# One-hot products and chunk matmuls of the count stage, in two runs a tile or interleaved by batch

### What is the reference?

```python
def _spmm(h, src, dst, inv_deg):
    msg = h[src]
    agg = segment_sum(msg, dst, num_segments=h.shape[0])
    return agg * inv_deg[:, None]
...
for i in range(1, K_STEPS + 1):          # K_STEPS = 6, gamma = 0
    term = _spmm(term, src, dst, inv_deg) / float(i)
    out = out + term
```

### Which lines change?

`products` and `first_step` are cut into `count_batch` and `first_chunks`. From tile 1 on, batch b of tile n is followed by CHUNKS[b] chunk matmuls of tile n-1: none behind the first batch, 3 or 4 behind each other. The matmuls, their operands, their banks and the other engines' code are the same. The waits ahead of a tile's chunks now stand behind batch 1 of the next tile, where they stood behind its batch 7.

```diff
+CHUNKS = (0, 3, 3, 4, 4, 4, 4, 3)
...
-            def products(n):
-                for b, size in enumerate(BATCHES):
...
+            def count_batch(n, b):
+
+                h = 2 * b // NB
+                if b % (NB // 2) == 0:
+                    pe.wait_ge(S["oh_ready"], 2 * n + h + 1)
+                pe.wait_ge(S["batch_out"], NB * n + b + 1)
...
+            def first_chunks(n, j, c0, c1):
+
+                if c0 == 0:
+                    pe.wait_ge(S["batch_out"], 4 + NB * n + NB)
+                    pe.wait_ge(S["sum_ready"], n + 1)
+                    apart(pe)
+                for c in range(c0, c1):
...
-                ins.then_inc(S["tile_done"], 1)
...
+                if c1 == T:
+                    ins.then_inc(S["tile_done"], 1)
+
+            def first_step(n, j):
+                first_chunks(n, j, 0, T)
+
+            def count_and_step(n, j):
+
+                at = 0
+                for b in range(NB):
+                    count_batch(n, b)
+                    if CHUNKS[b]:
+                        first_chunks(n - 1, (j - 1) % R, at, at + CHUNKS[b])
+                        at += CHUNKS[b]
+
+            for b in range(NB):
+                count_batch(0, b)
+            for j in range(1, R):
                 if j == 2:
                     pe.wait_ge(S["kvbd_ready"], KC)
-                if j:
-                    first_step(j - 1, j - 1)
+                count_and_step(j, j)
             with pe.Fori(1, ROUNDS) as i:
                 for j in range(R):
-                    products(R * i + j)
-                    first_step(R * i + j - 1, (j - 1) % R)
+                    count_and_step(R * i + j, j)
```

More of the change, by code:

```diff
@@ L60 @@
 NB = len(BATCHES)
+CHUNKS = (0, 3, 3, 4, 4, 4, 4, 3)
+assert sum(CHUNKS) == T
 SAMPLES = (5, 5, 5, 5, 6)
@@ L1384, in _ @@
             pe.wait_ge(S["deg_ready"], 1)
-            def products(n):
-                for b, size in enumerate(BATCHES):
[L1389 to L1404, removed]
+            def count_batch(n, b):
[3 more added lines that the diff above has]
+                pe.wait_ge(S["batch_out"], NB * n + b + 1)
+                g = sum(BATCHES[:b]) - HALVES[0] * h
+                for s in range(BATCHES[b]):
+                    ins = mm(banks(4 + b % 4)[:, P * s:P * s + P], oh[h][:, 1, :, g + s], oh[h][:, 0, 0:P, g + s],
+                             start=True, stop=True)
+                ins.then_inc(S["batch_done"], 1)
+            def first_chunks(n, j, c0, c1):
[4 more added lines that the diff above has]
+                for c in range(c0, c1):
                     if isinstance(n, int) and n == 0:
@@ L1411, in first_step @@
                              start=(c == 0), stop=(c == T - 1))
-                ins.then_inc(S["tile_done"], 1)
-            for j in range(R):
-                products(j)
+                if c1 == T:
[12 more added lines that the diff above has]
+            for j in range(1, R):
                 if j == 2:
                     pe.wait_ge(S["kvbd_ready"], KC)
-                if j:
-                    first_step(j - 1, j - 1)
+                count_and_step(j, j)
             with pe.Fori(1, ROUNDS) as i:
                 for j in range(R):
-                    products(R * i + j)
-                    first_step(R * i + j - 1, (j - 1) % R)
+                    count_and_step(R * i + j, j)
             pe.wait_ge(S["batch_out"], 4 + NB * T)
```

### What does the profiler show before the change?

The page is one execution under the profiler, slowest core; times in us unless marked ns, Lnnn a source line. Parts: engine busy times, 40 slices in busy tenths (PEclk is TensorE's granted clock), DMA queues, the critical chain, the costliest instruction groups (busy, mean ns, idle before and its releaser), DMA issues.

```text
span 1513.5 us, 20834 instructions
## 1 busy us (share of the span) xinstructions
PE 1375.3 (91%) x6449; PEld 720.5 (48%) x6449; DVE 661.5 (44%) x1375; ACT 436.1 (29%) x813; POOL 118.7 (8%) x183
## 2 busy tenths in 40 slices
PE   3289859999999998999999999999999999938997
PEld 2135535444444455544444444444444555515675
DVE  2388786444444432222222222222222455567666
ACT  0133355334433432111111111111111222225644
POOL 1132630000000000000000000000000000003121
PEclk9689976777777789999999999999999999959999
DMA  3400021110011101122222222222222111020001
GB/s 129 131 24 1 9 85 32 32 32 29 24 32 32 31 21 53 33 74 74 75 74 74 74 74 74 74 74 74 74 74 75 63 64 57 17 63 18 18 20 30
DMA packets 42107, 80.18 MB, mean 53 GB/s; under 512 B 2350, under 2 KB 21971, under 8 KB 42074
## 3 DMA queue, kind: packets, MB, share of 16 engines
q1 hardware_dynamic: 40596, 78.01, 16.0%
q10 hardware_dynamic: 1078, 1.43, 0.3%
q0 software_dynamic: 400, 0.33, 0.1%
HBM read 59.95 MB, written 19.81 MB: 53 GB/s over the span
## 4 chain that ended last, share of the span: by engine, by line
PE 79%; DVE 7%; issue 5%; ACT 4%; SPq 3%; DMA 2%; POOL 1%; DVEq 0%; ACTq 0%; POOLq 0%
PE ps L1487 45%; PE ps L1410 13%; PE ps L1395 10%; PE ps L1600 3%; ACT big L717 2%; SPq L347 2%; PE ps L1468 2%; DMA region<-in_src 1%; PE ps L1532 1%; PE ps L1449 1%; PE ps L1582 1%; PE ps L1321 1%; PE ps L1287 1%; ACT big L722 1%; PE ps L1282 1%
## 5 line engine op out<-in xcount | busy, mean ns | idle before, releaser
L1487 PE MATMUL ps<-big,region 125*128 125x512 f16 x3125 | 678.4, 379 | 0.0
L1487 PEld LDWEIGHTS ps<-big,region 125*128 125x128 fp8e4 x3125 | 305.6, 98 | 363.5
L958 DVE SCALAR_TENSOR_TENSOR region<-ps,deg,region 125x256 f32<-125x256 f32 x125 | 60.5, 484 | 512.5 <-ACT region L609 512.5
L609 ACT ACTIVATE region<-ps,deg 125x256 f32<-125x256 f32 x150 | 71.0, 473 | 615.8 <-PE ps L1487 441.2
L1410 PE MATMUL ps<-big,region 125*128 125x512 f16 x625 | 199.0, 493 | 0.0
L1395 PE MATMUL ps<-region 128*128 128x125 f16 x625 | 147.7, 409 | 10.4 <-DVE deg L978 10.4
L1410 PEld LDWEIGHTS ps<-big,region 125*128 125x128 fp8e4 x625 | 75.7, 121 | 118.8 <-issue 80.0
L625 ACT ACTIVATE region<-ps 125x375 fp8e4<-125x375 f32 x200 | 118.8, 594 | 34.7 <-PE ps L1395 30.0
L1395 PEld LDWEIGHTS ps<-region 128*128 128x128 f16 x625 | 87.6, 140 | 66.4 <-DVE deg L978 10.5
L936 DVE TENSOR_TENSOR region<-region 128x3072 f16<-128x3072 f16 (+1 forms) x50 | 97.5, 1992 | 4.8 <-PE ps L1395 4.1
L524 POOL COPY acc<-region 125x256 f32 x25 | 10.0, 400 | 1101.9 <-ACT region L686 1101.9
(11 more groups left out here) (241 smaller groups left out, 991.3 us busy)
## 6 DMA issues: line engine op xcount, KB each, us to landing
region<-counts SPq DMA_DIRECT2D x125, 390.6 KB
counts<-region SPq DMA_DIRECT2D x25, 390.6 KB
windows<-region SPq DMA_DIRECT2D x1, 3328.0 KB, 13.8
x<-in_x SPq DMA_DIRECT2D x5, 625.0 KB
term_dram<-acc SPq DMA_DIRECT2D x1, 3125.0 KB
out<-region SPq DMA_DIRECT2D x25, 125.0 KB
big<-in_e_w SPq DMA_DIRECT2D x4, 512.0 KB, 3.9
w_kv<-in_w_kv ACTq DMA_DIRECT2D x1, 512.0 KB, 3.6
```

The source lines that it names most:

```text
L609: act.activation(lo_part[:, j, :], banks(j % 3)[0:P, D:2 * D], ACT.Copy, scale=deg[0:P, bass.ds(at, 1)]).then_inc(S["low_part"], 1)
L958: dve.scalar_tensor_tensor(u_sum[:, j, :], banks(j % 3)[0:P, 0:D], deg[0:P, bass.ds(at, 1)], lo_part[:, j, :], ALU.mult, ALU.add).then_inc ...
L1487: ins = mm(banks(j % 3)[:, :], stage[0:P, j, 128 * c:128 * c + 128].bitcast(F8), u[src][:, c, :], start=(c == 0), stop=(c == T - 1))
```

### How fast was the old version?

| what | value |
|---|---|
| median of 3 runs | 1514.53 us (1512.84 to 1514.66) |
| profiled execution, span | 1513.5 us |
| PE busy | 1375.3 us (91%), 6449 matmuls |
| DVE, ACT busy | 661.5 us (44%), 436.1 us (29%) |
| chunk matmuls, L1410 | 625, 199.0 us busy |
| products, L1395 | 625, 147.7 us busy |

### Did it help?

Change in run time: -3.8%.

The woven kernel takes 1455.53 us (median of 4 runs, 1453.58 to 1458.0) where the kernel before, beside it, took 1514.6 us (1512.84 to 1515.06): a ratio of 0.9615, 95% interval 0.960 to 0.963, or 59.1 us less. The profiled execution spans 1456.1 us.

What follows compares the result with a forecast made beforehand. TensorE alone was taken to bound the count stage. A tile at full clock takes 5.43 + 5.75 = 11.18 us, 2.47 less; 24 tiles give 59: 1514.5 - 59 = 1455, plus 3 for half-clock stretches, 1458 us, range 1438 to 1518.

Steps and rivals of the forecast that it cites:

- TensorE alone sets the pace of the stage: Count stage: TensorE never idle, 7.90 us of chunks then 5.75 us of products, 13.65 us a tile; other engines have slack.
- Products let the clock fall and the next chunk run pays: Count stage, each tile: 125-column products lower the clock, so 25 chunks take 7.90 us, not 5.43 us at full clock.
- Weaving as such is worth nothing: Count stage: the change removes no instruction and moves no data; only the clock hangs on the new neighbours.
- The mix would hold the clock: Woven count stage: groups of 3 products and 3 or 4 chunks stay at 1.00; a tile takes 11.18 us, 2.47 less.
- A clock that alternates would give about today's time, 1505 to 1520 us: Woven count stage: middle case between clock held at 1.00 and at 0.50, kernel at 1505 to 1520 us.
- The 3 us that I added for stretches at half clock: Allowance added to the 1455 us sum for single stretches at half clock, giving 1458 us.
- The new waits would end early: Count stage: last batch's eviction and one-hots end before TensorE needs them; VectorE and ScalarE busy some 6 us of 11.
- The strongest way to the other side: Count stage: diluted chunks keep the clock at 0.50, a tile takes 16.6 us, kernel about 1585 us; chance of slower 0.15.

### Why was the prediction right?

The forecast was 1458 us, a gain of about 57 us, from one cause: TensorE's clock would stay up. Measured were 1455.53 against 1514.6 us, 59.1 us less. Main cause: with the 3 or 4 chunk matmuls of tile n-1 behind each batch of one-hot products, the granted clock of the count stage stays at 1.00 (2.4 GHz) where its mean was 0.75, and the 25 chunks of a tile take 5.4 us instead of 7.90. That is 24 x 2.5 = 60 us, less 2 us for the first chunks of the stage, which still ran at 0.50.

- **TensorE alone sets the pace of the stage.** Right. It was busy in all of the 260 us from 240 to 500 us after the change, as in all of the 320 us from 240 to 560 us before it, so every microsecond that its own instructions lose is gained.
- **Products let the clock fall and the next chunk run pays.** Right, and shown without the change: with the two runs of a tile kept and two useless 512-column matmuls behind every batch of products, the clock stayed at 1.00 and the chunk run took 5.40 us. 87 us of added work lengthened the kernel by only 29.3 us; the 58 us between the two are about the gain of the change. What it is in the products that lets the clock fall (their 125 columns, their slow pace of 0.230 us each, or operands that are nearly all zeros) was not separated by any run.
- **Weaving as such is worth nothing.** The sum had no term for it, rightly. With the weaving made coarse (12 and 13 chunks, 4 borders a tile instead of 15), a tile at full clock took 11.16 us against 11.13, and the kernel took 1474.59 us because the clock fell in every second tile: 12 chunk runs of 4.4 instead of 2.8 us, 19 us in all. With the chunks cut from 512 to mostly 256 columns in both orders the woven kernel took 1399.5 us and the one with two runs 1433.6 us: 34.1 us apart, close to the 38 us that the chunks of the latter lost at half clock, and not 59.
- **The mix would hold the clock.** Right, but the ground given for it was weak, and here there was luck. It rested on two late stretches at 1.00 in which TensorE was busy only 2.32 of 3.40 us and 3.17 of 4.00 us. The share of busy time could not carry the step: before the change TensorE was busy without a gap, and the clock fell in every tile. What those stretches do share with the mix is that wide and narrow matmuls alternate in them (512 and 113 columns, L1582 of the kernel before). The runs give the step firm ground: even mostly 256-column chunks held 1.00 when woven, in the one execution that has a trace. One extra wide matmul a batch in an otherwise unbroken run of products held it only part of the time (mean 0.93, 1510.99 us), as did the coarse weaving with its product runs of 2.8 and 3.0 us.
- **A clock that alternates would give about today's time, 1505 to 1520 us.** Too narrow. It did not come to that with the fine weaving, but under the coarse one the clock alternated (mean 0.93) and the kernel took 1474.59 us, 40 us below today's time: how much is lost depends on how many wide matmuls stand in the stretches at 0.50.
- **The sizes.** A tile was forecast at 11.18 us and took 11.13; a chunk at 0.217 us and a product at 0.230 us were the same in both orders. The 3 us that I added for stretches at half clock were of about the right size but lie in one place: in the kernel after, the stage's first 10 chunks ran at 0.50 and took 0.427 us each, 2.1 us more than at 1.00. The clock was at 0.50 when the stage began, and the 31 products ahead of these chunks, 7.30 us without a gap, did not raise it.
- **The new waits would end early.** Right. From 260 to 500 us VectorE waited for TensorE's products 21 times, 62.6 us in total, before it could build the next one-hots, and no TensorE matmul waited for anything. The line of VectorE in the waits of the kernel after, 260 to 500 us (who waited for whom: us in total, times, longest):

```profile
DVE region L938 <- PE ps L1397: 62.6, 21, 3.2
```

The strongest way to the other side, a clock held down at 0.50 by the dilution of chunks with products (1585 us), did not come about.

The Trainium skill, "TensorE: Matmul & The Clock Gate", section "Wait — 56ns, not 53.3ns?", has back-to-back 512-column matmuls at 426.7 ns at the lower clock and 215.7 ns at the upper. The trace agrees: in the kernel after the first group of 3 chunks, at 0.50, took 1.28 us, or 427 ns each, and the later ones 0.65 us, or 217 ns each (its chain of waits):

```profile
226.27 7.30 PE ps L1397 x31
233.57 1.28 PE ps L1413 x3
...
248.08 0.65 PE ps L1413 x3
```

The same page, section "HAM oscillation — how this bites in real kernels", ties the fall of the clock to gaps in which TensorE stands idle. Here the clock fell without such a gap: in the kernel before TensorE was busy in all of the 320.00 us from 240 to 560 us, the mean clock was 0.75, and each of the 23 chunk runs that lie wholly between 250 and 559 us took 7.76 to 7.90 us where 25 chunks at 1.00 take 5.4. The clock fell during the products of every tile.

### What carries over to other kernels?

An engine that shows as fully busy can still run at half clock: read the granted clock in windows of about a microsecond inside one period of the loop, and ask which instructions stand ahead of each fall. If the clock falls in a long run of narrow, slowly paced matmuls like the products here (125 columns, 0.230 us each, 5.75 us a run) and wide ones follow, set the wide ones between them in small groups; what can be won is about half of the wide matmuls' time at 0.50 (0.427 us a chunk there, 0.217 us at 1.00), and no more. The narrow ones need not gain: the products took 7.30 / 31 = 0.235 us each at 0.50 and 1.38 / 6 = 0.230 us at 1.00.

### What did the runs show of the hardware that was not expected?

- Adding work can make a kernel slightly shorter: with one 512-column matmul without use behind every batch of products, 43 us of work in all, the kernel took 1510.99 us where the kernel before took 1514.33 (ratio 0.9966, interval 0.9947 to 0.9985).
- How the wide matmuls are spread mattered more than how many columns they have. Woven thin chunks (23 x 256 + 2 x 512 = 6912 columns a tile, in groups of 3 or 4) held 1.00 from 240 us to the end of the stage in the profiled execution; 25 chunks of 512 columns in groups of 12 and 13, 12800 columns a tile, had a mean of 0.93.
- A kernel in which the clock falls only at times can be uneven: the one with a single extra matmul a batch ran from 1500.2 us (mean clock 0.958 over the kernel) to 1520.48 us (0.942) over 10 runs, while the kernel with two extra, its count stage at 1.00, stayed within 1540.63 to 1545.46 us over 4.
- Products without a gap did not raise the clock: in the kernel after, the 31 products that open the stage ran for 7.30 us and the clock stayed at 0.50; it rose some 5 us after the first chunk.
- A product of 125 columns took nearly the same time at either level of the clock, 0.235 us at 0.50 and 0.230 us at 1.00, where a chunk of 512 columns took 0.427 and 0.217 us. Why a product is that slow was not tried; its operands are read with a stride, and what that costs stays open.
